# New order tables for every engine's program in a two-layer attention and expert kernel

### What does this kernel compute?

```python
xn = _layernorm(x)
s = _L0_attn_ref(xn, ...)      # windowed attention, two branches (windows of 10 and 20 tokens), up-projection, GELU FFN
g = _silu(_L0_ffn_ref(xn, ...))  # 8 experts, top 2 of them per token, and one shared expert
x = x + s * g
xn = _layernorm(x)
s = _L1_attn_ref(xn, ...)      # full attention of 512 tokens, 16 heads of 8, softplus magnitudes turned by cos and sin
g = _silu(_L1_ffn_ref(xn, ...))  # 8 experts of width 352, top 2 per token
x = x + s * g
```

### What was edited?

Only the numbers in `MOVED` and `MOVED1` are new. Every engine does the same operations on the same buffers with the same waits, in an order that differs in places. Most of the new entries name steps in which the engine in question has no work (a window step on GpSimd, `max_first` anywhere), and move nothing. The diff below is cut to entries of steps in which the engine has work.

```diff
 MOVED = {
-'POOL': {'send': -5.1, ('tail', 2): 1.0, 'split': 3.5, 'mul0': 0.3, ('qk', 2): 1.3, ('less', 0): 1.1, 'mul1': -1.1, ('tail', 3): 0.1, ('even', 0): -0.9, ('less', 1): -1.3}
+'POOL': {'send': -3.9, ('tail', 2): 1.7, 'split': 3.6, 'mul0': 0.6, ('qk', 2): 1.3, ('less', 0): 1.1, 'mul1': -1.0, ('tail', 3): 0.4, ('even', 0): 0.5, ('less', 1): 0.1, ('qk', 0): 0.7}
...
-'PE': {'down_e': 1.7, ('tail', 6): -1, ('window', 10): 1.5, ('tail', 7): -0.8, ('window', 8): 0.8, 'sorted': -3.0, ('tail', 0): -0.7, ('pair', 1): 1, ('window', 6): 0.1}
+'PE': {'down_e': 1.7, ('tail', 6): -1.0, ('window', 10): 0.5, ('tail', 7): -0.5, ('window', 8): 0.8, 'sorted': -2.8, ('tail', 0): -0.7, ('pair', 0): -1.1, ('window', 6): 2.4}
...
-'ACT': {('tail', 6): -1, ('tail', 2): 0.3, ('window', 3): 0.8, 'split': -2.3, 'sorted': -2.6, ('window', 12): 0.4, 'silu': 1, ('gate', 0): -0.4, ('tail', 5): -0.5, ('tail', 0): -0.6, ('tail', 4): -0.3}
+'ACT': {('tail', 6): -1.1, ('tail', 2): -0.8, ('window', 3): 0.5, 'split': 1.9, 'sorted': -2.3, ('window', 12): 0.3, 'silu': 1.1, ('gate', 0): -0.8, ('tail', 5): -0.5, ('tail', 0): -0.6, ('gate', 1): -0.1}
...
 MOVED1 = {
-'DVE': {'norm_first': -1.5, 'sum_first': -3.1, 'mix_first': -3.0, 'route_first': -0.6, 'hilo_first': 0.1, 'mix1': 2.1}
+'DVE': {'norm_first': -1.1, 'sum_first': -7.0, 'mix_first': -2.9, 'route_first': -4.6, 'hilo_first': 1.5, 'mix1': 2.3, 'sum1': 0.6}
...
-'POOL': {'stats_first': -1.0, 'hilo': 4.0, 'get1': -0.9, 'get_first': -6.7, 'mag_first': 0.9, 'mag': -2}
+'POOL': {'stats_first': -0.5, 'hilo': 3.4, 'get1': 0.8, 'get_first': -5.3, 'mag_first': 1.9, 'mag': -3.4, 'send_first': 1.8}
...
-'PE': {'qk_first': 0.6, 'logits_first': 0.1, 'v_first': 0.3, 'route_first': -0.6}
+'PE': {'qk_first': 0.3, 'logits_first': 1, 'v_first': 0.9, 'route_first': -4.5, 'scores_first': 0.2, 'wo': 2.3}
...
-'SP': {'stack': -1, 'minus_first': -2.9, 'stack_first': 1}
+'SP': {'stack': -2.5, 'minus_first': -1.9, 'stack_first': 3.3}
...
```

More of the change, by code:

```diff
@@ L64 @@
 BLOCKS_AT = SEND_AT + 72
-MOVED = {'POOL': {('window', 11): 0.1, 'send': -5.1, ('tail', 2): 1.0, ('qk', 6): -0.6, 'sub1': -1, ('qk', 5): -1, 'split': 3.5, 'mul0': 0.3, ('qk', 2): 1.3, ('less', 0): 1.1, 'mul1': -1.1, ('tail', 3): 0.1, ('even', 0): -0.9, ('less', 1): -1.3}, 'DVE': {('less', 0): 0.9, ('even', 0): 0.6, ('even', 1): 0.3, ('tail', 1): 0.7, 'yev': 1.4, ('window', 14): -1.5, ('qk', 9): 1.5, ('window', 18): 0.1, ('qk', 6): 0.4, ('window', 11): 1.0, ('qk', 8): 0.1, ('qk', 7): 0.3, ('window', 20): -0.6, 'clip': 0.1, 'act': 0.4, ('window', 13): 0.6, ('window', 10): -0.5, ('window', 7): -0.4, 'mul0': 1.5, ('qk', 0): 1.5, ('qk', 2): -0.3, ('less', 1): -1}, 'PE': {'down_e': 1.7, ('tail', 6): -1, ('window', 10): 1.5, ('tail', 7): -0.8, ('window', 8): 0.8, 'sorted': -3.0, ('tail', 1): -0.6, ('tail', 0): -0.7, ('tail', 4): 0.5, ('pair', 1): 1, ('window', 4): -0.4, ('window', 3): -0.1, ('window', 6): 0.1}, 'ACT': {('tail', 6): -1, ('tail', 2): 0.3, ('window', 3): 0.8, 'split': -2.3, 'sorted': -2.6, ('window', 12): 0.4, 'silu': 1, ('gate', 0): -0.4, ('tail', 5): -0.5, ('tail', 0): -0.6, ('tail', 4): -0.3}, 'plan': {'period': 9, 'step': 3, 'start': 1}, 'SP': {('window', 14): 2.1, ('pair', 0): 2.2, 'yev': 5.5, 'split': 5.4}}
@@ new lines @@
+MOVED = {'POOL': {('window', 11): -1.5, 'send': -3.9, ('tail', 2): 1.7, ('qk', 6): 3.1, 'sub1': -2.6, 'split': 3.6, 'mul0': 0.6, ('qk', 2): 1.3, ('less', 0): 1.1, 'mul1': -1.0, ('tail', 3): 0.4, ('even', 0): 0.5, ('less', 1): 0.1, ('window', 20): -6.2, 'clip': -1.9, ('pair', 1): -2.5, ('window', 4): -0.6, ('window', 13): 6.1, ('window', 0): -3.9, ('window', 6): -2.5, ('tail', 6): 0.9, ('tail', 5): -4.6, ('window', 1): 5.2, ('pair', 0): -1.1, ('window', 16): -4.1, ('window', 2): 1.5, ('gate', 0): 2.1, ('window', 8): 5.9, ('window', 18): 3.6, 'down_e': -4.4, ('window', 19): -4.0, ('tail', 0): 7.9, 'yev': -4.7, ('window', 12): 1.2, ('tail', 1): -1.4, 'sorted': 6.3, ('window', 7): 9.9, ('qk', 0): 0.7, ('window', 15): -4.7, ('window', 5): -2.3, ('tail', 4): -4.7, ('window', 9): 1.9, 'act': 7.1, ('tail', 7): -1.3, ('window', 10): 4, ('qk', 9): -2.6, ('window', 14): -0.1, 'silu': 1, ('window', 17): 1}, 'DVE': {('less', 0): 0.9, ('even', 0): 0.3, ('even', 1): 0.4, ('tail', 1): 1.0, 'yev': 1.4, ('window', 14): -1.5, ('qk', 9): -1.4, ('window', 18): 6.5, ('qk', 6): 3.4, ('window', 11): 0.4, ('qk', 8): -0.9, ('qk', 7): 0.6, ('window', 20): -0.5, 'clip': 0.1, 'act': 0.4, ('window', 13): -0.3, ('window', 10): -0.5, ('window', 7): -0.4, 'mul0': 1.5, ('qk', 0): 1.2, 'split': 8.7, ('window', 5): -3.0, ('window', 0): -18.0, ('tail', 4): 1.7, 'down_e': 2.2, ('tail', 5): -6.2, ('window', 15): 1.3, ('tail', 3): 0.2, ('window', 4): 3.5, ('pair', 1): -0.6, 'silu': -1.8, ('tail', 6): -2.3, ('window', 2): 2.5, ('window', 8): 3.2, 'sub1': -1.6, ('less', 1): -0.9, ('tail', 2): 2.1, ('window', 12): -1.2, ('window', 16): -3.3, ('window', 1): 6.8, ('window', 17): -0.8, ('pair', 0): -1, ('window', 3): -7.7, ('tail', 0): 0.7, 'mul1': 0.1, ('window', 9): -0.1, 'send': -5.2, ('tail', 7): -0.3, ('qk', 2): 0.3, ('window', 6): 2, 'sorted': -4.1, ('window', 19): -0.1}, 'PE': {'down_e': 1.7, ('tail', 6): -1.0, ('window', 10): 0.5, ('tail', 7): -0.5, ('window', 8): 0.8, 'sorted': -2.8, ('tail', 1): -0.5, ('tail', 0): -0.7, ('tail', 4): 0.7, ('window', 4): -0.4, ('window', 3): -0.2, ('window', 6): 2.4, ('window', 7): -5.4, ('window', 14): 1.7, ('window', 0): -6.1, ('window', 2): 1.5, ('window', 11): -2.4, 'act': 0.9, 'mul1': -2.2, ('pair', 0): -1.1, ('window', 17): 1.6, ('window', 16): 2.4, ('window', 1): 4.6, ('window', 18): 3.4, 'mul0': -5.1, 'sub1': -1.6, ('qk', 6): 8.3, ('less', 1): 5.1, ('tail', 2): -0.1, ('window', 12): -2.8, 'send': 5.0, 'yev': 0.9, 'silu': 9, ('qk', 2): 1.3, 'clip': 5.0, ('window', 13): -0.8, ('gate', 1): 1.0, ('gate', 0): -2.3, ('window', 5): -2.3, ('tail', 3): 4.0, ('window', 9): 0.2, ('window', 19): -0.2, ('qk', 9): 0.4, ('qk', 0): 7.7, ('window', 20): 1, ('qk', 1): 1, ('window', 15): -4.7, ('less', 0): -4}, 'ACT': {('tail', 6): -1.1, ('tail', 2): -0.8, ('window', 3): 0.5, 'split': 1.9, 'sorted': -2.3, ('window', 12): 0.3, 'silu': 1.1, ('gate', 0): -0.8, ('tail', 5): -0.5, ('tail', 0): -0.6, ('window', 17): 4.0, 'send': 3.9, ('less', 0): 1.8, ('window', 7): -0.9, ('even', 0): 0.8, ('window', 6): -6.9, ('window', 0): -7.6, ('less', 1): -5.9, ('tail', 7): 6.0, ('window', 11): -2.3, ('pair', 0): -6, ('window', 4): 0.7, 'mul1': 3.4, ('window', 2): 0.8, ('window', 18): 5.2, 'sub1': -1.6, ('qk', 6): 8, ('tail', 3): -4.2, ('tail', 1): -3.9, 'yev': 1, ('window', 16): -0.9, ('window', 15): -5.7, 'clip': 3.1, ('pair', 1): -1.9, ('window', 10): 3, 'mul0': 1.3, ('window', 1): 6.0, ('window', 13): -1.2, ('qk', 0): 1.8, ('window', 9): 3.6, ('window', 20): 2.1, ('window', 19): -2.9, ('even', 1): 5, ('qk', 2): 4.3, ('qk', 9): 0.4, ('window', 14): 4.1, ('gate', 1): -0.1, ('window', 5): -1.3, ('qk', 1): 4}, 'plan': {'period': 9, 'step': 3, 'start': 1}, 'SP': {('window', 14): 2.1, ('pair', 0): 2.2, 'yev': 5.5, 'split': 5.1, ('tail', 6): -1.1, ('window', 4): -0.6, ('qk', 1): 1.1, ('window', 0): -6.4, ('window', 11): 2.5, ('even', 0): 4.8, ('window', 2): -0.2, ('window', 18): 0.4, 'sub1': 2.4, ('qk', 6): 8, ('less', 1): -0.9, ('tail', 2): 0.9, ('window', 12): 0.2, ('pair', 1): -0.9, ('window', 1): 4.9, 'sorted': 0.3, ('window', 15): -4.7, ('window', 13): -0.8, ('window', 6): 1, 'silu': -0.3, ('window', 5): 2.7, 'mul1': 0.1, ('window', 17): 2.0, ('window', 9): 0.2, 'send': -1.1, ('window', 16): -0.3, ('tail', 7): -0.3, ('qk', 2): 0.3, ('qk', 9): 0.4, 'clip': -4.3, ('qk', 0): -0.3, ('window', 10): 2, 'down_e': 1, ('window', 20): -1, ('window', 19): -0.1}}
@@ L115, in plan0 @@
     return out + [item for _, item in sorted(timed, key=lambda t: t[0])]
-MOVED1 = {'DVE': {'norm_first': -1.5, 'hilo': 1.7, 'mix1': 2.1, 'sum_first': -3.1, 'mix_first': -3.0, 'stats_first': -2.5, 'mag': 0.2, 'sum': 3, 'logitsev': 1.5, 'mix1_first': -8, 'stats': 3, 'sum1_first': -0.1, 'ot_first': 0.1, 'route_first': -0.6, 'max_first': 3, 'hilo_first': 0.1, 'route': 1}, 'POOL': {'stats_first': -1.0, 'hilo_first': 1.7, 'hilo': 4.0, 'get1': -0.9, 'get_first': -6.7, 'send': 1.7, 'get': -0.3, 'get1_first': 1.4, 'stats': 2, 'mag_first': 0.9, 'mag': -2}, 'ACT': {'qkev_first': 0.7, 'sum1': 2.0, 'sum_first': -2.2, 'ln': 0.5, 'vev_first': 0.9, 'ln_first': -1.5, 'exp_first': 0.4, 'sum': 1.5, 'sum1_first': 2, 'woev': 1, 'qkev': 0.1, 'route_first': -0.6}, 'PE': {'qk_first': 0.6, 'max_first': -0.4, 'norm': -1.4, 'turn': 0.1, 'logits_first': 0.1, 'v_first': 0.3, 'qk': 0.5, 'logits': -1.5, 'wo_first': 0.3, 'oq_first': 0.1, 'route_first': -0.6, 'route': 1}, 'SP': {'mix1_first': 2.4, 'mix1': 1.7, 'minus': 3.4, 'stack': -1, 'minus_first': -2.9, 'stack_first': 1}}
```

(1 more changed line is left out.)

### What does the profiler show before the change?

The page is one execution under the profiler, slowest core; times in us unless marked ns, Lnnn a source line. Parts: engine busy times, 40 slices in busy tenths (PEclk is TensorE's granted clock), DMA queues, the critical chain, the costliest instruction groups (busy, mean ns, idle before and its releaser), DMA issues.

```text
span 1360.1 us, 16143 instructions
## 1 busy us (share of the span) xinstructions
PE 979.3 (72%) x5318; PEld 522.8 (38%) x5318; DVE 876.6 (64%) x1348; ACT 698.4 (51%) x1039; POOL 577.7 (42%) x580
## 2 busy tenths in 40 slices
PE   6554477777776624577677778777999987788884
PEld 5221234444443412132232223225888852323231
DVE  6572766656655555877877764645666668865861
ACT  3231245544544432467766457674443457666674
POOL 6367545767774164053712456650000025706210
PEclk9877688888988865589788787978999999898899
DMA  8613445554555119224322441626656634544400
GB/s 257 247 41 102 145 101 149 142 161 136 166 137 152 62 34 117 34 47 62 49 30 34 64 85 42 114 79 128 199 195 203 195 79 72 94 56 63 72 18 15
DMA packets 86482, 142.12 MB, mean 104 GB/s; under 512 B 14973, under 2 KB 43774, under 8 KB 86398
## 3 DMA queue, kind: packets, MB, share of 16 engines
q1 hardware_dynamic: 77726, 123.50, 37.4%
q0 software_dynamic: 8192, 16.79, 5.4%
q10 hardware_dynamic: 480, 0.79, 0.5%
HBM read 58.17 MB, written 40.37 MB: 72 GB/s over the span
## 4 chain that ended last, share of the span: by engine, by line
PE 31%; DVE 11%; ACT 10%; DMA 5%; issue 4%; SPq 3%; POOL 3%; DVEq 0%; ACTq 0%; POOLq 0%
PE PS L917 7%; PE PS L876 6%; ACT P L984 5%; PE PS L936 5%; PE PS L894 4%; PE PS L856 3%; SPq L497 3%; DVE MX L1742 3%; DMA KS<-MAG 3%; PE PS L842 2%; POOL A L1315 2%; PE PS L681 1%; PE PS L676 1%; DVE XNT L1479 1%; ACT MAG L984 1%
## 5 line engine op out<-in xcount | busy, mean ns | idle before, releaser
L1742 DVE TENSOR_REDUCE MX<-PS 128x2 f32<-128x1024 f32 x256 | 306.7, 1222 | 135.0 <-PE PS L856 129.2
L984 ACT ACTIVATE P<-PS 128x1024 f32<-128x1024 f32 x256 | 262.1, 1024 | 155.3 <-PE PS L894 151.0
L856 PE MATMUL PS<-KS,QS 62*128 62x512 f32 x512 | 142.4, 553 | 56.2 <-DVE MX L1742 41.5
L894 PE MATMUL PS<-QS,KS 64*128 64x512 f32 x512 | 127.8, 495 | 73.5 <-ACT P L984 70.1
L1315 POOL DMA_INDIRECT A<-Y1D,POS x64 | 62.5, 976 | 274.6 <-DMA Y1D<-YE 186.7
L876 PE MATMUL PS<-P,V 128*32 128x512 f32 x1024 | 161.3, 706 | 0.1
L856 PEld LDWEIGHTS PS<-KS,QS 62*128 62x128 f32 x512 | 55.2, 212 | 203.9 <-DVE MX L1742 96.9
L917 PE MATMUL PS<-XRH,WH 128*128 128x512 f32 (+1 forms) x276 | 103.8, 417 | 0.4 <-DVE A L1668 0.4
L894 PEld LDWEIGHTS PS<-QS,KS 64*128 64x128 f32 x512 | 54.9, 210 | 126.1 <-ACT P L984 115.8
L775 PE MATMUL PS<-XST,WB 128*128 128x512 f32 x184 | 98.8, 679 | 0.0
L1334 POOL DMA_INDIRECT XS1D<-XN,POS x64 | 61.7, 964 | 64.5 <-DVE MX L1742 42.3
(11 more groups left out here) (222 smaller groups left out, 1857.3 us busy)
## 6 DMA issues: line engine op xcount, KB each, us to landing
WH<-W1SD SPq DMA_DIRECT2D x23, 704.0 KB, 4.5
WS<-WD SPq DMA_DIRECT2D x64, 200.0 KB, 4.3
QS<-EH SPq DMA_DIRECT2D x64, 128.0 KB, 4.4
KS<-EH SPq DMA_DIRECT2D x60, 128.0 KB, 5.8
WB<-in_wb SPq DMA_DIRECT2D x23, 322.0 KB, 2.9
XS<-XS0D SPq DMA_DIRECT2D x23, 256.0 KB, 4.1
Y0D<-YE SPq DMA_DIRECT2D x23, 256.0 KB, 4.3
XS<-XS1D SPq DMA_DIRECT2D x23, 256.0 KB, 3.9
```

The lines of the kernel that those rows point to most:

```text
L856: signal(pe.matmul(PS[:, s % 4, :], QS[rows, u % 3, hp, 128 * t:128 * t + 128], KS[rows, u % 3, hp, :], start=True, stop=True), "ms")
L894: signal(pe.matmul(PS[:, 4 + s % 2, :], KS[rows, u % 3, hp, 128 * k:128 * k + 128], QS[rows, u % 3, hp, :], start=True, stop=True), "st")
L984: act.activation(*a, **k).then_inc(sem[name], 1)
L1742: go("mx", dve.tensor_reduce(MX[:, u % 2, t].rearrange("p (o h) -> p o h", o=2)[:, :, hp], PS[:, s % 4 - 1:s % 4 + 1, :], AX.X, ALU.max))
```

### How long did it take before?

| | |
|---|---|
| median of 3 runs | 1358.07 us (1357.62 to 1360.31) |
| span of the profiled execution | 1360.1 us, beside the slowest timed run of 1360.31 us |
| granted TensorE clock, mean | 0.846 |
| TensorE matmul busy | 979.3 us, 72% |
| VectorE busy | 876.6 us, 64% |
| ScalarE busy | 698.4 us, 51% |
| GpSimd busy | 577.7 us, 42% |

### Faster or slower?

Run time went down by 1.4%.

| | before | after |
|---|---|---|
| median | 1357.84 us (4 runs, 1351.99 to 1360.31) | 1336.38 us (4 runs, 1334.16 to 1344.22) |
| ratio | | 0.9858, 95% interval 0.9823 to 0.9892 |
| span of the profiled execution | 1360.1 us | 1333.2 us, beside a run time of 1334.98 us |
| granted TensorE clock, mean | 0.846 | 0.859 |

The kernel is 21.5 us faster; 15 were predicted. The page of the kernel after: the span, and of each engine the busy time, its share and the instructions.

What follows compares the result with a forecast made beforehand. The prediction took GpSimd's loop over the first half's batches, idling where other engines come late, as the main place to gain. Terms of 9, 3 and 3 us made 15 off 1358: 1343 us, range 1320 to 1363.

Steps and rivals of the forecast that it cites:

- ScalarE's squares ahead of the expert gates: First half's GpSimd loop: squares begin before the gate evictions, so GpSimd waits less for rstd; 1.5 us per batch, 9 us.
- the way to the other side: First half: first product's matmul, behind a pair of expert matmuls, delays GpSimd's second product; 18 us lost, 1370 us; slower 0.21.
- The third product ahead of the subtraction of the maximum: First half's GpSimd loop: with its matmul ahead of the projection, shortens the 2.29 us maximum wait by 0.5, 3 us in all.
- VectorE's combine four slots up: Second half: removes ScalarE's 0.55 us stall before its SiLU in seven batches; 4 us at most, 3 counted.
- The order of `pv` and scores is only rotated: Second half: the changed order of pv and scores is a mere rotation; no gain or loss was counted for it.

### Why the total came out near, and which steps of it did not hold

- **Faster, by 15 us forecast and 21.5 measured.** The direction held, but that the size came near is luck: 12 of the 15 us were to come from the first half's loop, in which GpSimd takes one batch's windows after another, and a turn of that loop became 0.5 us longer. Most of the 21.5 us came from a place that the sum didn't count.
- **"ScalarE's squares ahead of the expert gates let GpSimd go on earlier and bring 9 us, 1.5 for each of six batches": the step that failed.** The stall vanished as described: GpSimd's waits for the squares fell from 32.5 us to 12.2, and what is left is one wait behind the loop. But GpSimd runs its list in order, and other steps of it, the q·k products, began to wait instead: 10.8 us for TensorE's head sums, which now stand behind a whole pair of expert matmuls, and 10.6 us more, about 2 us a turn, which end where ScalarE's eviction of Q, K and V ends (at 330.18 us, the product begins at 330.31). The change put that eviction behind the squares. Together GpSimd's waits for these were 43.5 us before and 43.9 after, and a turn of the loop went from 39.0 to 39.5 us. With the head sums and the eviction put back where they were, and the squares left early, a turn took 37.0 us and the kernel 1326.7 us. So the gain was there, 2.0 us a turn beside the 2.0 counted (1.5 for the squares and 0.5 for the next step), and two other parts of the same change took it back. The prediction knew of the head sums, but only as the way to the other side, and not of the eviction; both belonged into the sum.
- **"The third product ahead of the subtraction of the maximum brings 3 us": mis-sized in what reached the end.** GpSimd's wait for the maximum went from 2.29 to 1.90 us in the turn read, 0.4 where 0.5 was counted, and nothing of it is left in the turn of 39.5 us.
- **The first half's real gain, 4.8 us, was not in the sum.** It comes from the opening, before the loop, where TensorE had stood 11.9 us in front of a head sum with no operand yet, with expert pairs behind it. The first window's maximum came at 81.8 us instead of 89.8. With the head sums and the eviction of Q, K and V put back it came at 84.8, so most of this gain isn't theirs; that it is the earlier pairs is argued from the waits, not shown by a run.
- **"VectorE's combine four slots up removes a stall of ScalarE, 3 us": right as far as it went, and the missed term stood beside it.** All waits of ScalarE's gate for VectorE fell by 3.3 us (27.2 to 23.9). But the stretch from the start of the second half to the expert blocks fell by 17.2 us (444.9 to 427.7), and no term counted that.
- **The main cause of the outcome: VectorE's work was moved off GpSimd's long instructions.** In the old order VectorE's normalising of a batch began 0.37 us after GpSimd's operations on the Q and K magnitudes, 2.36 us each, and four instructions of 0.34 us took 9.37 us. In the new order they end 0.05 us ahead of them and take 1.11 us. Over the stretch the time that VectorE's instructions ran beyond their usual length, the excess, fell from 18.5 to 2.2 us. The test kept the old order and made GpSimd's instructions short in two batches, leaving out most of their work: the kernel went from 1356.8 to 1340.6 us, with no excess left. In the new order the same cut is worth less: 6.5 us of the stretch, against 19.1 in the old. So of 17.2 us about 12.6 hang on the overlap, to a few us, as each stretch is of one execution. That GpSimd's own work was the limit in the old order doesn't fit: in the chain of work that ended last, followed back from the last instruction, it stands with 1.3 us in this stretch, before as after. TensorE's clock isn't the cause either: with only the order of scores and `pv` taken over, the granted clock of the stretch was 0.80 and the stretch 441.0 us; in the old order with GpSimd's work short it was 0.79 and the stretch 425.8. The Trainium skill, page "SBUF — State Buffer", section "Who interferes with whom", says that VectorE's copies and tensor-scalar operations in their two-port modes, and instructions with two SBUF inputs beside a GpSimd instruction that reads SBUF, contend with GpSimd for a shared port pair, and that whoever issues first holds it for the whole instruction while the other is blocked. This trace agrees that VectorE was held until GpSimd's instruction was over: its four normalisations took 9.37 us beside four of them and 1.11 us free of them. Who came first it doesn't show: three of the four normalisations have starts 0.07 to 0.08 us ahead of the GpSimd instruction that held them.
- **"The order of `pv` and scores is only rotated": held, with a condition that the prediction didn't state.** The rotation alone in the old kernel gave 1353.8 us, a ratio of 0.9981 (0.9950 to 1.0013); undone on both engines in the new one it gave 1339.5. But undone on TensorE alone it gave 1377.6 us, since ScalarE then waits 1.61 us for a result that TensorE makes after the scores.
- **How the missed term could have been read.** The slowest normalisation took 2516 ns against a median of 342 in the trace before. A mean over its 32 instructions hides this; the maximum doesn't. Which order avoids the overlap is harder to foretell. The new one does it by 0.05 us for these normalisations, and shifts of 0.3 and 0.4 slots on TensorE brought 6.3 us of the excess back; that part of the gain hangs on a small margin.
- **Open:** about 4.6 us of the stretch that don't hang on GpSimd's long instructions; what VectorE's moves bring alone, as no run moved only them; how the head sums and the eviction share the loss in the loop; the opening's cause; and the 4.8 us behind the expert blocks, a size by which that stretch also differs between kernels with the same table of the second half (253.3 to 258.2 us).

### What carries over to other kernels?

When GpSimd and VectorE work side by side, look in the trace for VectorE instructions whose longest is several times their median, and at what GpSimd does then; moving them by a microsecond, or making GpSimd's instructions shorter, can be worth more than the waits that stand out; here it was about 12.6 us, where the forecast's largest term was 9. In a program whose engines run fixed lists, a removed wait is a gain only if the next step in that list isn't waiting too: add up the waits of the whole turn, and put every move of the same change that feeds the loop into the sum. Where two engines' lists hold the same round of steps, move a step on both: here moving the scores on TensorE alone cost 41 us, and on TensorE and ScalarE together nothing that could be measured.

### What did the runs show of the hardware?

The stretching goes by GpSimd's instruction, not by VectorE's length: a VectorE copy of 0.17 us took 2.22 us, a normalisation of 0.34 us up to 2.52, and a tensor-tensor operation of 0.43 us 2.60, each beside GpSimd instructions that themselves stayed at 2.35 to 2.49 us. An operation of the combine of 0.35 us, with its inputs in SBUF, took 5.16 us; the GpSimd instruction that began during it took 4.54.

What VectorE reads makes a difference. In the old kernel, under the same GpSimd instruction that began at 745.07 us, a copy from PSUM (L1435) took its usual 0.41 us, while the copy from SBUF that followed (L1440) took 1.20 instead of 0.17. The maxima of the scores, tensor-reduces read from PSUM, took 1.23 us beside GpSimd's work and without it. The same section of the Trainium skill says that a tensor-reduce never contends on trn2. The 1.23 us agree with it.

What GpSimd does makes a difference too. Beside its issues of indirect transfers, about 1 us each, no normalisation of the old kernel took over 0.56 us, and VectorE's own operations on the magnitudes took 1.22 to 1.23 us, against 1.21 to 1.23 free of it.
